# A token mix split between ScalarE and VectorE, constant products ahead of x, and a new order of the work

## The chip, the cores and the metric

The kernel runs on one core of one Trainium2 chip. The metric is the device time of one execution in microseconds. Of the kernel before, three runs gave a median of 220.98 us (220.45 to 222.88).

## The reference

An input x of 8 sequences, 512 tokens and 128 channels goes through two blocks of two layers each. Every layer adds its result to its input and normalises over the channels: `x = layernorm(x + layer(x))`, four norms in all (norm1 to norm4 below).

- Layer 1 is a gated state space layer: two projections of x to 256 inner channels (x_proj and z), a causal convolution with 4 taps over the tokens and a SiLU, a decay and an input gate from further products, a linear recurrence over the tokens, the gate with SiLU(z), and a product back to 128 channels.
- Layer 2 is a product with rounded (fp8) x and weights, and a bias.
- Layer 3 is attention at each token position across the 8 sequences: logits from squared distances of queries and keys, a softmax, a product with the values.
- Layer 4, which the change touches, mixes each token with the one before it in its sequence (zero before the first):

```
x_prev = concatenate([zeros, x[:, :-1, :]])
xr = mu_r * x + (1.0 - mu_r) * x_prev
xk = mu_k * x + (1.0 - mu_k) * x_prev
out = sigmoid(xr @ W_r) * (square(relu(xk @ W_k)) @ W_v)
```

## The kernel before

Everything lies with its channels on the 128 partitions. The 4096 tokens are cut into 8 chunks of 512 columns, each with 64 tokens of each of the 8 sequences, so the recurrence goes from chunk to chunk. The whole activation stays in SBUF. Each step of the computation is a small function of a chunk number (`project`, `conv_silu`, `scan`, `norm1` and so on), written once for the engine that does it.

The order of the work is written out by hand: each engine has a `pipeline(...)` call with a place number for every step and chunk, and issues its steps in the order of these numbers. Engines wait for each other by semaphores only, so a step that waits holds up all that stands behind it on its engine. Eight numbers belong to chunks 0 to 7; `None` means that the chunk does not take this step. In the same way PE's results are put in seven rotating PSUM banks by the digits of the string BANKS; the step `take` waits until the bank's last reader is done.

How a norm is made: ScalarE squares the columns (`square1` to `square4`, L628), PE multiplies the squares with the constant matrix `mean_w` (`var1` to `var4`), ScalarE takes logarithm and exponential to get the inverse deviation (`inv_std`, L639 and L641), VectorE multiplies (`norm1` to `norm4`; L949 is norm4). This comes in two forms. For a chunk c under `SPREAD[n]` it is done in strips: PE makes four 32-partition strips of 128 columns each (eight records in the trace), ScalarE works on 128 columns instead of 512, and two DMAs on SP's queue (`keep_rstd`, L259, and `spread_rstd`, L265) write the rows to DRAM and read them back to all partitions. For the other chunks PE makes the full 128x512 result and nothing is transferred. SPREAD = (4, 6, 6, 5) makes 21 norms in strips.

ScalarE's functions come from tables. The helper `table(name)` issues a table load (L545 to L551) where the table that a step needs isn't the one loaded: keep_z and conv_silu need silu, steps needs softplus, sigmoids needs sigmoid, inv_std and softmax_exp need the table with logarithm and exponential, and the tanh of sigmoid_gates and gate_sigmoid is taken from silu or sigmoid, whichever is loaded, else from sigmoid. Squares, copies and Identity need none. Thus the number of loads follows from ScalarE's written order.

At the start SP issues the weights for the projection, then x of the first two chunks in one DMA (L230), then the rest; ScalarE's queue issues the identity and the small vectors. PE begins with `turn_rows`, which needs the identity, and then `project` of chunk 0, which needs x. VectorE fills some constants, `mean_w` among them (L723).

Layer 4 before: when norm3 of a chunk is done, VectorE makes `difference` (L922, x_prev - x into `x_diff`, a tile shared with `sq`), then `mix_k` and `mix_r` (L930, L935), each difference * (1 - mu) + x. PE multiplies (`mix_keys`, `mix_gate`), ScalarE does `relu_squared` and `gate_sigmoid`, PE `mix_values`, VectorE `gate_values` and `sum4`, PE `centre4`, and norm4 and `store` end the chunk.

## Time and profile before

| | |
|---|---|
| median of 3 runs | 220.98 us |
| profiled execution, its own time | 222.41 us |
| its span | 220.6 us |
| PE busy | 203.0 us, 1635 matmul records |
| VectorE busy | 189.3 us, 332 instructions |
| ScalarE busy | 175.0 us, 305 instructions, 25 of them table loads |
| DMA | 15.86 MB |

The profile is one execution of the program. Its span runs from the first to the last instruction; the execution's own time holds a little more around it. "Busy" is the time in which at least one instruction of the engine runs. A float32 product leaves two matmul records. All steps of PE have line L293, the helper that records a matmul, so they are told apart by their tiles: `xT,w_in` is a projection of x, `silu_z,mean_w` a variance, `c_gate,w` the queries or keys. PEld is the weight load ahead of a matmul.

### The profile page before, as it was taken

The numbers are of one execution on the slowest core, as the hardware profiler recorded it, in microseconds if no ns is written. First come the engines' busy times: TensorE is split into PE (matmuls) and PEld (weight loads), VectorE is DVE, ScalarE is ACT, GpSimd is POOL, SyncE is SP. The second block draws the span as 40 slices with busy tenths as digits, with TensorE's granted clock in tenths as the row PEclk, the third lists the DMA queues.
The fourth block names the chain that finished last, engine by engine and source line by source line (L and its number), as shares of the span: only waits on it lengthen the run. The fifth ranks groups of instructions, "written<-read, shape, count | busy, mean of one in ns | idle before, by whom it ended". The sixth has DMA issues, their size and how long they took to land.

```text
span 220.6 us, 4259 instructions
## 1 busy us (share of the span) xinstructions
PE 203.0 (92%) x1635; PEld 99.0 (45%) x1640; DVE 189.3 (86%) x332; ACT 175.0 (79%) x305; POOL 0.2 (0%) x4
## 2 busy tenths in 40 slices
PE   2999999999999999999796998989999999999990
PEld 1354444444444444443332456446766555443320
DVE  4199999999979999999999989998689987599734
ACT  2476589781798999989577787777979999989982
POOL 0000000000000000000000000000000000000000
PEclk9999999999999999999999799999999999999999
DMA  5940003600050042014301113001111200312445
GB/s 154 369 151 0 0 4 99 190 0 0 27 166 2 1 121 70 0 52 143 97 0 48 51 49 84 17 3 48 51 51 51 76 26 3 97 49 49 143 143 190
DMA packets 16204, 15.86 MB, mean 72 GB/s; under 512 B 1300, under 2 KB 12200, under 8 KB 16184
## 3 DMA queue, kind: packets, MB, share of 16 engines
q1 hardware_dynamic: 15896, 15.51, 22.2%
q8 instruction: 13, 0.21, 0.4%
q10 hardware_dynamic: 288, 0.08, 0.2%
q14 instruction: 7, 0.06, 0.1%
HBM read 13.41 MB, written 2.17 MB: 71 GB/s over the span
## 4 chain that ended last, share of the span: by engine, by line
PE 62%; DVE 13%; ACT 13%; DMA 8%; issue 1%; SPq 0%; DVEq 0%
PE psum L293 62%; DMA silu_z<-norm_rows_kept 5%; DMA xT<-x_t 2%; ACT silu_z L628 2%; ACT xconv L682 2%; DMA norm_rows_kept<-silu_z 1%; ACT decay L680 1%; DVE c_gate L881 1%; DVE xconv L850 1%; ACT silu_z L639 1%; ACT silu_z L641 1%; DVE c_gate L949 1%; ACT L551 1%; DVE state L822 1%; DVE c_gate L876 1%
## 5 line engine op out<-in xcount | busy, mean ns | idle before, releaser
L293 PE MATMUL psum<-xconv,comb 128*128 128x512 f32 x64 | 28.7, 599 | 0.0
L293 PE MATMUL psum<-xT,w_in 128*128 128x512 f32 (+1 forms) x56 | 27.1, 627 | 1.3 <-DMA xT<-x_t 1.3
L793 DVE SCALAR_TENSOR_TENSOR state<-xp,vec,state 128x512 f32<-128x512 f32 x30 | 20.5, 746 | 5.6 <-ACT state L578 5.5
L293 PE MATMUL psum<-silu_z,mean_w 128*32 128x128 f32 (+1 forms) x190 | 20.8, 324 | 3.2 <-ACT silu_z L628 2.9
L293 PE MATMUL psum<-xT,decay 128*128 128x512 f32 x48 | 21.2, 596 | 0.0
L293 PE MATMUL psum<-c_gate,w 128*128 128x512 f32 x32 | 18.1, 673 | 1.0 <-DVE c_gate L881 0.9
L822 DVE TENSOR_TENSOR_SCAN state<-decay,state 128x1024 f32<-128x1024 f32 x8 | 18.3, 2292 | 0.3
L639 ACT ACTIVATE silu_z<-psum,eps 128x128 f32<-128x128 f32 (+1 forms) x32 | 15.1, 471 | 3.9 <-PE psum L293 3.8
L293 PEld LDWEIGHTS psum<-xconv,comb 128*128 128x128 f32 x64 | 11.8, 190 | 14.2 <-issue 13.0
L293 PEld LDWEIGHTS psum<-xT,w_in 128*128 128x128 f32 x56 | 11.0, 208 | 14.1 <-issue 13.6
L293 PE MATMUL psum<-xconv,w 128*128 128x512 f32 x32 | 16.7, 609 | 0.4 <-DVE xconv L930 0.3
L293 PEld LDWEIGHTS psum<-silu_z,mean_w 128*32 128x32 f32 (+1 forms) x190 | 7.0, 118 | 19.5 <-ACT silu_z L628 11.9
L293 PE MATMUL psum<-state,w 128*128 128x512 f32 x32 | 15.5, 605 | 0.0
L293 PE MATMUL psum<-decay,w 128*128 128x512 bf16 (+1 forms) x35 | 13.7, 480 | 1.4 <-DVE decay L872 1.0
L293 PEld LDWEIGHTS psum<-xT,decay 128*128 128x128 f32 x48 | 9.0, 188 | 12.1 <-issue 12.1
L641 ACT ACTIVATE silu_z<-silu_z 128x128 f32<-128x128 f32 (+1 forms) x32 | 13.4, 420 | 1.0
L605 ACT ACTIVATE decay<-psum,vec 128x512 f32<-128x512 f32 x16 | 10.3, 687 | 2.7 <-PE psum L293 2.6
L595 ACT ACTIVATE xconv<-psum,vec 128x512 f32<-128x512 f32 x6 | 4.1, 688 | 9.5 <-PE psum L293 9.5
L628 ACT ACTIVATE silu_z<-psum 128x512 f32<-128x512 f32 x16 | 9.4, 587 | 2.7 <-PE psum L293 2.7
L577 ACT ACTIVATE xp<-psum 128x512 f32<-128x512 f32 x10 | 6.0, 604 | 6.6 <-PE psum L293 6.6
L838 DVE SCALAR_TENSOR_TENSOR state<-xconv,four_d,state 128x512 f32<-128x512 f32 x16 | 11.2, 744 | 0.0
L798 DVE SCALAR_TENSOR_TENSOR state<-b_gate,xconv 128x1024 f32<-128x1024 f32 x8 | 9.7, 1215 | 1.6 <-DMA c_gate<-gate_rows_kept 1.6
(119 smaller groups left out, 396.3 us busy)
## 6 DMA issues: line engine op xcount, KB each, us to landing
silu_z<-norm_rows_kept SPq DMA_DIRECT2D x21, 256.0 KB, 3.3
b_gate<-gate_rows_kept SPq DMA_DIRECT2D x8, 256.0 KB, 3.3
c_gate<-gate_rows_kept SPq DMA_DIRECT2D x8, 256.0 KB, 3.8
out_t<-c_gate SPq DMA_DIRECT2D x8, 256.0 KB, 2.2
xT<-x_t SPq DMA_DIRECT2D x1, 1536.0 KB, 8.5
w<-weights SPq DMA_DIRECT2D x1, 576.0 KB, 9.1
xT<-x_t SPq DMA_DIRECT2D x1, 512.0 KB, 4.7
w<-weights SPq DMA_DIRECT2D x1, 512.0 KB, 5.0
```

The lines of the kernel that those rows point to most:

```text
L293: return nc.tensor.matmul(out, lhs_t, rhs, start=first, stop=last, skip_group_check=open_group)
L577: nc.scalar.activation(here[:, h, :, HALO:], in_chunk(source), ACT.Copy).then_inc(xp_kept, 1)
L595: nc.scalar.activation(xconv[:, c, h, :], psum_of("conv", c, h), ACT.Silu, bias=vec[:, V_CONV_B + h:V_CONV_B + h + 1]).then_inc(xconv_done, 1)
L605: nc.scalar.activation(decay[:, c, h, :], psum_of("dt", c, h), ACT.Softplus, bias=vec[:, V_B_DT + h:V_B_DT + h + 1]).then_inc(dt_sum, 1)
L628: nc.scalar.activation(sq[c], source, ACT.Square).then_inc(sq_done[n], 1)
L639: nc.scalar.activation(out, var, ACT.Ln, bias=eps[:, 0:1]).then_inc(var_read[n], 1)
L641: nc.scalar.activation(out, out, ACT.Exp, scale=-0.5).then_inc(rstd_done[n], 1)
L682: nc.scalar.activation(k_act[c], k_relu[c], ACT.Square).then_inc(kact_done, 1)
L793: stt(out=part, in0=xp[:, at % 2, h, :, tap:tap + SPAN], scalar=vec[:, col:col + 1], in1=part, op0=ALU.mult, op1=ALU.add).then_inc(after, 1)
L798: stt(out=state[:, c], in0=b_gate[:, c % 2, :].unsqueeze(1).broadcast_to([P, HALVES, CHUNK]), scalar=1.0, in1=xconv[:, c], op0=ALU.add, op ...
L822: nc.vector.tensor_tensor_scan(flat, decay[:, c, :, :].rearrange("p h n -> p (h n)"), flat, 0.0, ALU.mult, ALU.subtract).then_inc(scan_don ...
L838: last = stt(out=g, in0=xconv[:, c, h, :], scalar=four_d[:, h:h + 1], in1=g, op0=ALU.mult, op1=ALU.add)
```

## The change

- The mix of layer 4: `difference` goes. ScalarE gets two new steps per chunk, `share_k` and `share_r`: each scales the neighbour, x_prev * (1 - mu), into the tile of xk or xr. VectorE's `mix_k` and `mix_r` then compute x * mu + that tile, in place. In chunk 0 a small instruction more writes the first column.
- PE multiplies the constant `mean_w` with itself nine times (WARM) before anything else, into a bank that is later overwritten. VectorE fills `mean_w` first, and a semaphore `warm_made` tells PE.
- The DMA of the first x is halved: SP loads sequences 4 to 7, and ScalarE's queue sequences 0 to 3, ahead of the identity and the vectors.
- SPREAD becomes (5, 6, 6, 6): norm1 of chunk 4 and norm4 of chunk 5 are made in strips too, 23 in all.
- The written order of all four engines and the bank string are new. Three of the orders stand here in full or in part (the rest is left out).

```diff
@@ -34,7 +34,8 @@
 EPS = 1e-5
 FP8_MAX = 448.0
 MASKED = 1e30
-SPREAD = (4, 6, 6, 5)
+WARM = 9
+SPREAD = (5, 6, 6, 6)
 
 
...
@@ -145,7 +146,7 @@
         step8 = k_ = k_relu = tiles(decay, 0)
         quant = [t.bitcast(BF16)[:, 0:CHUNK] for t in tiles(decay, 1)]
         k_sq = xr = tiles(decay, 1)
-        sq = x_diff = tiles(silu_z, 0)
+        sq = tiles(silu_z, 0)
         rstd = tiles(silu_z, 1)
         rstd_rows = [t[:, 0:P] for t in sq]
         x2 = result = [c_gate[:, c, :] for c in range(CHUNKS)]
...
-            sp.dma_start(whole[:, :, first], x_in[:, :, first]).then_inc(x_first, 16)
+            sp.dma_start(whole[:, SEQS // 2:, first], x_in[:, SEQS // 2:, first]).then_inc(x_first, 16)
...
+            pipeline((keep_rstd1, (8, 16, 20, 24, 25, None, None, None)),
+                     (spread_rstd1, (9, 18, 23, 27, 28, None, None, None)),
+                     (keep_rstd2, (19, 26, 30, 34, 36, 37, None, None)),
+                     (spread_rstd2, (22, 29, 32, 35, 38, 39, None, None)),
+                     (keep_rstd3, (31, 40, 41, 44, 47, 50, None, None)),
+                     (spread_rstd3, (33, 42, 43, 46, 49, 52, None, None)),
+                     (keep_rstd4, (45, 53, 54, 56, 60, 61, None, None)),
+                     (spread_rstd4, (48, 55, 57, 59, 62, 64, None, None)),
...
+            pe.wait_ge(warm_made, 1)
+            for _ in range(WARM):
+                mm(bank[0][:, 0:P], mean_w[:, :], mean_w[:, :])
...
-            pipeline((turn_rows, (0,)), (fold, (3,)), (convolve_x, (None, None, 7, 15, 16, None, None, None)),
-                     (project, (1, 2, None, None, None, 5, 6, 8)), (project_z, (18, 23, 24, 28, 33, 34, 39, 40)),
...
+            pipeline((turn_rows, (0,)), (fold, (4,)), (convolve_x, (None, None, 9, 15, 23, None, None, None)),
+                     (project, (1, 2, None, None, None, 5, 6, 16)), (project_z, (11, 20, 21, 24, 29, 41, 42, 43)),
+                     (prepare, (3,)), (dt_product, (8, 13, 14, 18, 26, 30, 33, 34)),
+                     (gate_means, (7, 10, 12, 17, 25, 27, 28, 35)), (out_proj, (19, 31, 32, 37, 44, 48, 54, 65)),
+                     (var1, (22, 36, 38, 45, 50, 55, 56, 66)), (ffn, (39, 52, 58, 69, 72, 78, 82, 93)),
+                     (var2, (40, 53, 62, 74, 81, 83, 91, 97)), (queries, (47, 63, 68, 87, 92, 98, 113, 119)),
+                     (keys, (46, 60, 70, 86, 96, 100, 102, 121)), (values, (49, 61, 79, 89, 99, 106, 115, 124)),
+                     (scores, (51, 67, 73, 95, 101, 111, 122, 133)), (turn, (57, 75, 85, 105, 112, 126, 130, 139)),
+                     (attend, (59, 80, 88, 108, 117, 129, 134, 142)), (var3, (64, 90, 94, 116, 123, 135, 138, 150)),
+                     (mix_keys, (71, 107, 110, 127, 136, 145, 147, 157)),
+                     (mix_gate, (76, 104, 109, 128, 140, 144, 146, 158)),
+                     (mix_values, (77, 114, 120, 131, 143, 148, 151, 160)),
+                     (centre4, (84, 118, 125, 137, 152, 153, 155, 161)),
+                     (var4, (103, 132, 141, 149, 154, 156, 159, 162)))
...
+            x_in = x_t.rearrange("p (b l) -> p b l", b=SEQS)
+            first = slice(0, 2 * SPAN)
+            act.dma_start(whole[:, 0:SEQS // 2, first], x_in[:, 0:SEQS // 2, first]).then_inc(x_first, 16)
...
+            def share(c, tile, which, done):
+
+                act.wait_ge(x3_done, c + 1)
+                at, skip_first = c * SPAN, int(c == 0)
+                part = in_chunk(tile[c])
+                if skip_first:
+                    nc.scalar.activation(part[:, :, 0:1], whole[:, :, 0:1], ACT.Identity, scale=0.0)
+                nc.scalar.activation(part[:, :, skip_first:], whole[:, :, at + skip_first - 1:at + SPAN - 1], ACT.Identity,
+                                     scale=one_minus_mu[:, which:which + 1]).then_inc(done, 1)
+
+            def share_k(c):
+                share(c, xk, 1, before_k)
+
+            def share_r(c):
+                share(c, xr, 0, before_r)
+
...
-            pipeline((keep_x, (0, 1, None, None, None, 3, 5, 7)), (keep_z, (21, 28, 34, 35, 43, 44, 49, 51)),
-                     (conv_silu, (2, 4, 6, 17, 18, 20, 23, 33)), (steps, (9, 13, 14, 24, 26, 27, 36, 37)),
-                     (sigmoid_gates, (8, 10, 11, 19, 22, 30, 32, 45)), (sigmoids, (12, 15, 16, 25, 29, 31, 38, 40)),
-                     (square1, (39, 41, 46, 48, 54, 57, 63, 96)), (inv_std1, (42, 47, 52, 53, 56, 61, 66, 98)),
-                     (rescale, (50, 55, 59, 62, 64, 68, 75, 101)), (square2, (58, 65, 69, 74, 79, 92, 103, 126)),
-                     (inv_std2, (60, 67, 71, 77, 81, 94, 109, 130)),
-                     (keep_queries, (72, 78, 83, 87, 95, 107, 116, 133)),
-                     (keep_keys, (70, 76, 82, 86, 88, 105, 119, 138)),
-                     (keep_values, (73, 80, 84, 90, 112, 113, 121, 139)),
-                     (softmax_exp, (85, 89, 93, 100, 111, 122, 129, 146)),
-                     (keep_turned, (91, 97, 104, 108, 115, 128, 134, 150)),
-                     (square3, (99, 106, 114, 118, 124, 135, 145, 153)),
-                     (inv_std3, (102, 110, 117, 123, 127, 141, 151, 156)),
-                     (relu_squared, (120, 125, 137, 140, 143, 154, 159, 164)),
-                     (gate_sigmoid, (131, 132, 136, 148, 149, 161, 162, 165)),
-                     (square4, (142, 147, 155, 158, 163, 167, 168, 170)),
-                     (inv_std4, (144, 152, 157, 160, 166, 169, 171, 172)))
+            pipeline((share_k, (84, 119, 121, 144, 153, 167, 169, 179)),
+                     (share_r, (85, 117, 124, 145, 154, 166, 168, 181)),
+                     (keep_x, (0, 1, None, None, None, 3, 4, 19)), (keep_z, (15, 22, 26, 29, 37, 51, 52, 54)),
+                     (conv_silu, (2, 8, 9, 16, 25, 27, 30, 38)), (steps, (6, 12, 14, 20, 31, 36, 42, 43)),
+                     (sigmoid_gates, (5, 10, 11, 18, 28, 33, 35, 48)), (sigmoids, (7, 13, 17, 24, 34, 39, 45, 55)),
+                     (square1, (21, 40, 41, 46, 56, 64, 67, 79)), (inv_std1, (23, 44, 50, 61, 62, 68, 70, 82)),
+                     (rescale, (32, 53, 59, 75, 78, 80, 81, 100)), (square2, (47, 63, 71, 90, 92, 96, 104, 111)),
+                     (inv_std2, (49, 65, 74, 91, 97, 98, 108, 114)),
+                     (keep_queries, (57, 77, 86, 106, 112, 116, 137, 139)),
+                     (keep_keys, (58, 72, 87, 103, 113, 120, 122, 141)),
+                     (keep_values, (60, 83, 99, 115, 125, 126, 136, 146)),
+                     (softmax_exp, (66, 88, 95, 118, 129, 140, 149, 159)),
+                     (keep_turned, (69, 93, 101, 123, 133, 148, 155, 162)),
+                     (square3, (73, 102, 107, 128, 138, 152, 158, 170)),
+                     (inv_std3, (76, 109, 110, 135, 143, 157, 161, 176)),
+                     (relu_squared, (89, 127, 131, 150, 160, 172, 174, 184)),
+                     (gate_sigmoid, (94, 130, 132, 151, 165, 171, 173, 185)),
+                     (square4, (105, 142, 147, 163, 177, 178, 183, 187)),
+                     (inv_std4, (134, 156, 164, 175, 180, 182, 186, 188)))
...
+            nc.vector.memset(mean_w[:, :], 1.0 / CHANNELS).then_inc(warm_made, 1)
...
-            def difference(c):
-                dve.wait_ge(x3_done, c + 1)
-                d = in_chunk(x_diff[c])
-                at, skip_first = c * SPAN, int(c == 0)
-                last = tt(d[:, :, skip_first:], whole[:, :, at + skip_first - 1:at + SPAN - 1],
-                          whole[:, :, at + skip_first:at + SPAN], ALU.subtract)
-                if skip_first:
-                    last = ts(d[:, :, 0:1], whole[:, :, 0:1], -1.0, None, ALU.mult)
-                last.then_inc(diff_done, 1)
-
             def mix_k(c):
-                dve.wait_ge(diff_done, c + 1)
-                stt(out=in_chunk(xk[c]), in0=in_chunk(x_diff[c]), scalar=one_minus_mu[:, 1:2], in1=x_chunks[:, c],
+                dve.wait_ge(before_k, c + 1)
+                stt(out=in_chunk(xk[c]), in0=x_chunks[:, c], scalar=vec[:, V_MU_K:V_MU_K + 1], in1=in_chunk(xk[c]),
                     op0=ALU.mult, op1=ALU.add).then_inc(xk_done, 1)
 
             def mix_r(c):
-                dve.wait_ge(diff_done, c + 1)
-                stt(out=in_chunk(xr[c]), in0=in_chunk(x_diff[c]), scalar=one_minus_mu[:, 0:1], in1=x_chunks[:, c],
+                dve.wait_ge(before_r, c + 1)
+                stt(out=in_chunk(xr[c]), in0=x_chunks[:, c], scalar=vec[:, V_MU_R:V_MU_R + 1], in1=in_chunk(xr[c]),
...
+                     (norm3, (97, 139, 140, 159, 167, 177, 178, 190)),
+                     (mix_k, (103, 145, 146, 162, 170, 180, 182, 191)),
+                     (mix_r, (104, 141, 148, 163, 174, 179, 181, 192)),
+                     (gate_values, (120, 152, 156, 168, 183, 185, 188, 195)),
+                     (sum4, (121, 153, 157, 169, 184, 186, 189, 196)),
+                     (norm4, (165, 187, 193, 194, 197, 198, 199, 200)))
```

## Rows read from the trace of the kernel before

**Rows 1.** The page, busy time of each engine (share of the span, instructions).
```profile
PE 203.0 (92%) x1635; PEld 99.0 (45%) x1640; DVE 189.3 (86%) x332; ACT 175.0 (79%) x305; POOL 0.2 (0%) x4
```
**Rows 2.** The page, the chain that ended last, shares of the span by engine.
```profile
PE 62%; DVE 13%; ACT 13%; DMA 8%; issue 1%; SPq 0%; DVEq 0%
```
**Rows 3.** Timeline of the start: start us, us, engine, line, operation.
```profile
0.93 0.17 DVE L723 MEMSET mean_w<- 128x128 f32 x1
1.19 0.68 SPq L230 DMA_DIRECT2D xT<-x_t  x1
...
3.61 1.20 PE L293 MATMUL psum<-const,w_in 128*128 128x128 f32 x4 [3.61 <-DMA const<-constants]
...
6.06 6.31 PE L293 MATMUL psum<-xT,w_in 128*128 128x512 f32 x8 [1.25 <-DMA xT<-x_t]
...
8.23 0.60 ACT L577 ACTIVATE xp<-psum 128x512 f32<-128x512 f32 x1 [5.30 <-PE psum L293]
...
12.21 1.88 PE L293 MATMUL psum<-decay,state 128*128 128x512 f32 x4
```
**Rows 4.** Timeline of the end, PE, ScalarE and VectorE.
```profile
212.68 2.27 PE L293 MATMUL psum<-silu_z,mean_w 128*128 128x512 f32 x4
...
214.99 0.69 ACT L639 ACTIVATE silu_z<-psum,eps 128x512 f32<-128x512 f32 x1
215.42 2.48 DVE L949 TENSOR_TENSOR c_gate<-psum,silu_z 128x512 f32<-128x512 f32 x4 [3.76 <-DMA silu_z<-norm_rows_kept]
215.71 0.63 ACT L641 ACTIVATE silu_z<-silu_z 128x512 f32<-128x512 f32 x1
```
**Rows 5.** The waits: who waited for whom, us in total, times, longest us.
```profile
PEld psum L293 <- ACT silu_z L628: 11.9, 14, 1.6
```
**Rows 6.** ScalarE by stretches: A:B, its length, busy (instructions), granted PE clock, DMA.
```profile
8.23:216.34 208.11, 173.71 (x304) 0.99 0.20 62
8.23:105.00 96.77, 79.20 (x125) 1.00 0.22 69
105.00:216.34 111.34, 94.51 (x179) 0.98 0.18 56
165.00:216.34 51.34, 48.45 (x89) 1.00 0.22 69
```
**Rows 7.** Timeline of PE near 120.
```profile
119.18 0.82 PE L293 MATMUL psum<-decay,w 128*128 128x512 bf16 x3 [0.99 <-DVE decay L872]
120.37 3.60 PE L293 MATMUL psum<-c_gate,w 128*128 128x512 f32 x4 [0.37 <-DVE c_gate L881]
```
**Rows 8.** All engines in two stretches, PE first; behind POOL the granted clock.
```profile
6.00:12.20 6.20, 6.14 (x8) 2.60 (x9) 1.80 (x3) 3.32 (x7) 0.00 (x0) 1.00 1.05 376
122.00:124.00 2.00, 2.00 (x7) 0.44 (x9) 2.00 (x6) 1.27 (x2) 0.00 (x0) 0.50 0.39 130
```
**Rows 9.** Groups by line and shape: count, busy us, mean ns, idle before.
```profile
L293 PE MATMUL psum<-silu_z,mean_w 128*32 128x128 f32 x168 | 8.9, 285 | 1.6 <-ACT silu_z L628 1.6
...
L922 DVE TENSOR_TENSOR silu_z<-xT 128x512 f32<-128x512 f32 x7 | 4.8, 688 | 0.1
```
**Rows 10.** Timeline of ScalarE, two stretches.
```profile
115.02 0.70 ACT L651 ACTIVATE xconv<-xconv,inv_scale 128x512 f32<-128x512 f32 x1
115.63 0.58 ACT L628 ACTIVATE silu_z<-psum 128x512 f32<-128x512 f32 x1
...
184.60 1.28 ACT L551 ACT_TABLE_LOAD   x1
185.90 0.37 ACT L639 ACTIVATE silu_z<-psum,eps 128x128 f32<-128x128 f32 x1
186.29 0.31 ACT L641 ACTIVATE silu_z<-silu_z 128x128 f32<-128x128 f32 x1
```
**Rows 11.** The chain of waits in order of time, near its end.
```profile
209.89 1.56 DMA norm_rows_kept<-silu_z
...
211.47 3.92 DMA silu_z<-norm_rows_kept
```

More of the change, by code:

```diff
@@ L171, in build @@
             sem(n) for n in ("x_first", "x_rest", "small_in", "z_in", "ident_in", "vec_in", "comb_in", "weights_in"))
-        filled = sem("filled")
+        filled, warm_made = sem("filled"), sem("warm_made")
         rows_ready, rows_made, diagonals_made, folds_ready, folds_made, conv_ready = (
@@ L204, in build @@
             sem(n) for n in ("turned_ready", "turned_done", "att_ready", "y3_done", "x3_done"))
-        diff_done, xk_done, xr_done, fk_ready, relu_done, kact_done = (
-            sem(n) for n in ("diff_done", "xk_done", "xr_done", "fk_ready", "relu_done", "kact_done"))
+        before_k, before_r, xk_done, xr_done, fk_ready, relu_done, kact_done = (
+            sem(n) for n in ("before_k", "before_r", "xk_done", "xr_done", "fk_ready", "relu_done", "kact_done"))
         fr_ready, r_done, fv_ready, rv_done, y4_done, cen_ready, out_done, stored = (
@@ L331, in convolve_x @@
                 if c == 0:
-                    pe.wait_ge(x_first, 16)
+                    pe.wait_ge(x_first, 32)
                 if c > 1:
@@ L722, in _ @@
             nc.vector.memset(sixteenth[:, :], 1.0 / STATE)
-            nc.vector.memset(mean_w[:, :], 1.0 / CHANNELS)
             nc.vector.memset(half_w[:, :], 0.5)
```

63 lines of the change are left out of this document (18 added, 45 removed).

## The prediction

> **What bounds the kernel now.** The reading starts with the busy times [rows 1]: TensorE (PE) works 203.0 of 220.6 us, VectorE 189.3, ScalarE 175.0. The chain of waits by engine [rows 2] has PE for 62% of the span, so PE is the first bound, VectorE and ScalarE take 13% each. The timeline of the start [rows 3] has the first product on x at 6.06, when x has landed. The timeline of the end [rows 4] has PE's last product over at 214.95 (212.68 + 2.27), then 1.4 us of ScalarE, norm4 and the last store: 5.65 us behind PE. So 220.6 = 6.06 + PE busy 201.8 (203.0 less the 1.20 before x) + idle within + 5.65, which leaves 7.1 us idle within. In the waits [rows 5] PE's weight loads waited longest, 11.9 us, for ScalarE's squares (L628): PE is full, and what it waits for is ScalarE. That engine's own stretches [rows 6] show 173.7 us of work in the 208.1 between 8.23 and 216.34: 34.4 us idle, of which 17.6 lie before 105 and 16.8 behind it, but only 2.9 in the last 51 us.
>
> Two places run slow. The eight product records on x at the start take 6.31 us, but the next four of that width, at 12.21, take 1.88, a spacing of 0.43 [rows 3]. Four at 120.37 take 3.60, a spacing of 0.86, and there the granted clock reads 0.50, the 1.2 GHz level, up to 124 [rows 7, 8]. The clock column reads 1.00 for the start [rows 8], but eight records fill 6.31 us only if nearly all stand 0.86 apart, the spacing of 1.2 GHz, and I go by that. The slow pace at the start follows on a PE nearly idle and ends under unbroken products; the drop at 120 follows on a wait of 0.99 us [rows 7] and ends under unbroken products too.
>
> **The change, part by part.**
>
> Start. VectorE's fill of mean_w is moved to the front (0.93, 0.17 us [rows 3]), so PE can begin its 9 constant products near 1.05. A float32 product leaves two records: 18 records of 128 columns. The four at 3.61, at the slow pace, take 1.20 us [rows 3], 0.22 to 0.25 each, so the 18 last 3.9 to 4.5 us, to 5.0 to 5.5. Behind them in PE's queue is turn_rows (0.5 to 0.9 us), which waits for the identity; that DMA now stands behind half of x on ScalarE's queue and lands about 0.45 us later, hidden under the constants. So the first product on x starts at 5.6 to 6.4, about 5.9 instead of 6.06. keep_rows moves back by the same 1.1 us; the fold that needs it now stands behind prepare, which covers it. x itself: half is now issued first on ScalarE's queue, about as early as w_in on SP's, some 0.5 us before the 1.19 of now [rows 3], and SP's own half has half the descriptors. That is worth 0 to 0.7 us of arrival, and nothing at PE, since PE is then busy with constants and turn_rows. The Trainium skill (Trainium Kernel Development and Optimization, the list ahead of Best Practices) says that DMAs issued from several engines share the same 16 DMA engines and save only issue time; by that x would land half a microsecond earlier at most, and the sum is the same.
>
> What the constants buy is the pace: PE has then worked nearly unbroken from 1.05. Eight records at 0.86 instead of 0.43 cost 3.4 us. If all run fast the gain is 3.4; if the slow stretch stays, as its place may differ from run to run, 0. I take 3.0, nearer the full gain, because both slow stretches of the trace ended while PE worked unbroken, after some 3.6 and 6 us of it [rows 3, 7], and some 5 us of products now precede x. The Trainium skill (TensorE: Matmul & The Clock Gate, on the warm-up) calls the number of slow products variable from run to run and the whole penalty under 1% of a typical span; 1% here would be 2.2 us, the trace has 3.4, and the trace decides.
>
> Norms in strips. norm1 of chunk 4 and norm4 of chunk 5 join the 21. A strip norm takes PE 0.42 us (8 records of 8.9 / 168 [rows 9]) and a whole one two records at 0.43: 0.9 us less for two. ScalarE's logarithm and exponential go from 0.69 + 0.63 [rows 4] to 0.37 + 0.31 [rows 10]: 1.3 less for two. Each puts a DMA round trip in (1.56 + 3.92 us in the chain's last one [rows 11]). For norm4 of chunk 5 ScalarE has some 7.8 us of other work in the new order before the last inv_std4, so the trip is covered. And the wait of the present end goes: now norm4 of chunks 4 to 7 start only at 215.42, when chunk 4's strip has come back, so that chunk 7 starts at 217.2 (215.42 + 3 x 0.60) although it was ready at 216.36 [rows 4]. 0.9 us less behind PE: 4.8.
>
> Token mix. VectorE loses eight differences of 0.69 us [rows 9], some 5 us as its works overlap a little, and mix_k, mix_r keep their price. VectorE goes to 184, no bound. ScalarE gains 16 scalings of 128x512 with a scale from SBUF; the nearest row is the rescale L651, 0.70 us long and 0.61 to the next start [rows 10]: 9.8 us, and 0.3 for two tiny columns of chunk 0. On the path of a chunk the difference (0.69) is replaced by a scaling (0.70) on another engine: no gain per chunk, but the mix now stands in ScalarE's queue. At the end share_k of chunk 7 waits for norm3, and behind it stand inv_std4 of chunk 4, share_r, inv_std4 of chunk 5, relu and gate: work that frees stores waits with it.
>
> Table loads. This is the largest term, and the diff doesn't say it. Walking ScalarE's written order through table() gives 24 changes of table now (25 loads with the first) and 35 in the new order: 11 more, seven of them before inv_std1 of chunk 3. A load takes 1.28 us, 1.30 from its start to the next work [rows 10]: 14.3 us. The Trainium skill (ScalarE: Activation LUTs, "What ACT_TABLE_LOAD costs") adds 1.38 us of drain to the load, 2.66 per switch: by that 29.3 us, and ScalarE alone would end near 222. The trace has no such drain: the load starts at 184.60 without idle time before it, and the next work at 185.90 [rows 10]; so that rule gets no chance here.
>
> ScalarE in all: 173.7 + 9.8 + 0.3 + 14.3 - 1.3 = 196.8 us.
>
> The clock drop at 120 costs 3.60 - 1.88 = 1.7 us [rows 3, 7]. It is an accident of gaps that the new order will have elsewhere or not: 0 to 1.7, I take 0.9.
>
> **The sum.** PE: 5.9 + (201.8 - 0.9 - 3.0 - 0.9 = 197.0) + 4.8 = 207.7 us plus its idle time within. ScalarE: its first work comes 2.17 us behind the first product now [rows 3], two slow records less in the new one, so at 7.2; 7.2 + 196.8 + 3.4 (216.34 to the end is 4.26, less 0.9) = 207.4 plus its idle time. Two engines stand at the same floor. PE's idle was 7.1 when ScalarE had 34.4 to spare; the span stays under 220.6 as long as ScalarE idles less than 13.2. In the stages it fits narrowly: seven loads (9.1) go into 17.6 idle before 105, and 9.8 + 0.3 + 5.2 - 1.3 = 14.0 into 16.8 behind it [rows 6]. I take 9 us of idle, between 7.1 and 13.2 and nearer the lower, since out_proj and the attention of early chunks are drawn forward and mix the stages: **216.7 us** of span. The median of the runs stood 0.4 above the profiled span (220.98 to 220.6; the profiled execution's own time was 222.41), so **217.1**.
>
> **Rivals.**
> - Forecast, 0.45: both floors plus 7.5 to 10.7 us idle: 215.5 to 218.8 in the runs.
> - Everything fits, 0.10: pace 3.4, no drop, idle 7: 5.9 + 195.8 + 4.8 + 7 = 213.5, some 212 to 215.5 in the runs.
> - Nothing measurable, 0.27: the pace at the start doesn't change (3.0 back), or ScalarE's fullness eats it: PE 210.7 + 9 = 219.7, 220.1 in the runs. For: the clock's rise can't be proved from one trace. Against: PE is kept at work nearly 5 us ahead of x.
> - Slower, 0.18: ScalarE becomes the bound. Place: its queue from the attention on, where 16 scalings stand between squares that PE waits for (already 11.9 us [rows 5]) and where it idled only 2.9 us in the last 51 [rows 6]. It decides from 13.2 us of idle on; if it keeps half of its present 34.4, 207.4 + 17.2 = 224.6, 225 in the runs. For: PE and ScalarE can't both be filled to 96% easily in queues that serve each other in order. Against: the added loads lie mostly where it was idle.
> - That the strips or the differences don't come out as said I give nothing: the counts follow from the code.
>
> A change under 1% (218.8 to 223.2) can't be told from none here. Faster by more: 0.45 + 0.10 = 0.55; same 0.27; slower 0.18. For 8 in 10 the range runs from 212.0 to 223.5, which leaves out some of the slower case and the best ends.
>
> **What would show it.** Start: the records on x spaced 0.43 and starting near 5.9; if spaced 0.86, the pace term is wrong. ScalarE: busy near 198 (196.8 and the first load), 36 loads, 16 scalings of about 700 ns; a share over 92% with idle under 13 us. VectorE busy near 184. PE busy near 198 from its first x product, and idle within of 9 us; waits for L628 over 15 us mean the slower rival. The end: last norm4 right behind the last exponential. A busy ScalarE far from 196.8, or an end over 6 us behind PE, would make the prediction wrong.

## The result: slower by 3.6%, and outside the range

| | before | changed |
|---|---|---|
| median of the runs, same chip | 221.93 us (4 runs, 220.45 to 223.06) | 229.62 us (4 runs, 229.41 to 230.14) |
| profiled span | 220.6 | 228.4 (own time 230.14) |
| ratio | | 1.0361, 95% interval 1.0296 to 1.0426 |

The forecast was 217.1 us with a range of 212.0 to 223.5. Each ratio here leaves out runs in the chip's slower state, of which the median of a_var2 below holds two (its other two runs took 229.67 and 231.04 us). The page of the changed kernel: busy times, chain by engine, and four groups.

```profile
PE 204.5 (90%) x1664; PEld 100.9 (44%) x1670; DVE 184.8 (81%) x323; ACT 196.7 (86%) x334; POOL 0.2 (0%) x4
...
PE 42%; ACT 38%; DVE 11%; DMA 6%; issue 2%; SPq 1%; ACTq 0%; DVEq 0%
...
L558 ACT ACT_TABLE_LOAD x13 | 16.7, 1283 | 0.2
...
L648 ACT ACTIVATE silu_z<-psum,eps 128x128 f32<-128x128 f32 (+1 forms) x32 | 14.6, 455 | 2.2 <-PE psum L294 2.0
...
L560 ACT ACT_TABLE_LOAD x9 | 11.5, 1283 | 0.2
```

Against [rows 1], ScalarE has risen from 175.0 to 196.7 us and VectorE fallen from 189.3 to 184.8, both as forecast. In the chain [rows 2] ScalarE has gone from 13% to 38% and PE from 62% to 42%: the end now hangs on ScalarE at many places where it hung on PE.

The timeline of the start and of the end of the changed kernel:

```profile
1.05 4.21 PE L294 MATMUL psum<-mean_w 128*128 128x128 f32 x18 [1.05 <-DVE mean_w L742]
...
5.40 0.85 PE L294 MATMUL psum<-const,w_in 128*128 128x128 f32 x4
6.08 3.60 PE L294 MATMUL psum<-xT,w_in 128*128 128x512 f32 x8
...
7.28 0.60 ACT L586 ACTIVATE xp<-psum 128x512 f32<-128x512 f32 x1 [3.75 <-DMA vec<-vectors]
...
223.84 0.69 ACT L648 ACTIVATE silu_z<-psum,eps 128x512 f32<-128x512 f32 x1 [1.22 <-PE psum L294]
224.56 0.63 ACT L650 ACTIVATE silu_z<-silu_z 128x512 f32<-128x512 f32 x1
225.22 0.69 DVE L966 TENSOR_TENSOR c_gate<-psum,silu_z 128x512 f32<-128x512 f32 x1 [1.48 <-ACT silu_z L650]
```

The first product on x starts at 6.08, and its eight records take 3.60 us where they took 6.31 [rows 3]. PE's last product is over at 223.82 (it keeps ScalarE waiting until 223.84), 4.6 us before the end. So both ends are as forecast, and what is lost is lost between them. All engines by stretches (A:B, its length, PE, weight loads, VectorE, ScalarE busy; behind POOL the granted clock). The kernel before:

```profile
8.00:150.00 142.00, 135.86 (x879) 63.34 (x881) 132.50 (x221) 112.48 (x190) 0.00 (x0) 0.99 0.20 63
...
90.00:120.00 30.00, 26.77 (x113) 10.46 (x112) 29.12 (x46) 25.22 (x45) 0.00 (x0) 1.00 0.20 62
...
105.00:150.00 45.00, 38.89 (x508) 19.74 (x504) 42.26 (x87) 33.28 (x65) 0.00 (x0) 0.96 0.15 46
150.00:216.34 66.34, 64.00 (x752) 33.81 (x752) 52.82 (x101) 61.23 (x114) 0.00 (x0) 1.00 0.20 63
160.00:216.34 56.34, 54.06 (x563) 27.18 (x563) 45.35 (x86) 52.16 (x97) 0.00 (x0) 1.00 0.22 67
```

The changed kernel:

```profile
8.00:150.00 142.00, 133.31 (x855) 61.94 (x859) 137.13 (x229) 123.51 (x204) 0.00 (x0) 1.00 0.21 62
...
90.00:120.00 30.00, 24.37 (x190) 11.15 (x192) 28.33 (x45) 24.87 (x43) 0.00 (x0) 1.00 0.16 47
...
150.00:180.00 30.00, 28.97 (x409) 16.72 (x408) 17.46 (x37) 29.51 (x56) 0.00 (x0) 1.00 0.12 37
...
150.00:225.20 75.20, 64.41 (x785) 33.35 (x784) 45.45 (x88) 71.16 (x129) 0.00 (x0) 0.98 0.23 71
161.00:225.20 64.20, 53.46 (x657) 26.91 (x656) 39.11 (x75) 60.47 (x109) 0.00 (x0) 0.97 0.21 66
...
7.28:225.20 217.92, 198.43 (x1640) 95.68 (x1644) 183.30 (x316) 195.39 (x333) 0.00 (x0) 0.99 0.22 66
6.08:223.82 217.74, 199.63 (x1644) 96.25 (x1648) 183.36 (x316) 194.08 (x331) 0.00 (x0) 0.99 0.22 66
```

The reader should see three things. At 150 us both kernels have nearly the same busy time of PE ahead of them (64.0 and 64.4; of the latter some 1.5 us, 75.2 x 0.02, come from a slower clock), so more than half of the 2.7 us gained at the start is spent. PE falls back between 90 and 120, where it does 24.4 us instead of 26.8. The loss itself comes later: behind 150 the changed kernel takes 78.4 us (228.4 - 150) and the kernel before took 70.6. There ScalarE has 71.2 us of work instead of 61.2, and works 95% of the time up to 225.2. And VectorE, full to 150 (137 of 142), is only half used in the 30 us behind it (17.5).

### The profile page after: what moved, and what is told of

It reads as the page before. It is cut to its first block, busy times and chain, and to the rows that moved or that the text cites. A ratio compares the mean times of both kernels' runs of the same rounds, so it can differ in the third digit from the quotient of the medians.

```text
span 228.4 us, 4345 instructions
## 1 busy us (share of the span) xinstructions
PE 204.5 (90%) x1664; PEld 100.9 (44%) x1670; DVE 184.8 (81%) x323; ACT 196.7 (86%) x334; POOL 0.2 (0%) x4
## 4 chain that ended last, share of the span: by engine, by line
PE 42%; ACT 38%; DVE 11%; DMA 6%; issue 2%; SPq 1%; ACTq 0%; DVEq 0%
PE psum L294 42%; ACT silu_z L637 5%; ACT L560 4%; ACT silu_z L648 4%; ACT silu_z L650 4%; ACT L558 3%; DMA silu_z<-norm_rows_kept 3%; ACT xconv L707 2%; ACT decay L694 2%; DMA const<-constants 2%; ACT xconv L694 2%; ACT decay L705 2%; ACT state L712 2%; ACT state L685 1%; ACT xconv L676 1%
## 5 line engine op out<-in xcount | busy, mean ns | idle before, releaser
L294 PE MATMUL psum<-xT,w_in 128*128 128x512 f32 (+1 forms) x56 | 24.6, 576 | 0.6 <-ACT silu_z L595 0.6
L294 PE MATMUL psum<-silu_z,mean_w 128*32 128x128 f32 (+1 forms) x202 | 19.2, 314 | 6.4 <-ACT silu_z L637 6.4
L294 PE MATMUL psum<-xconv,w 128*128 128x512 f32 x32 | 17.6, 638 | 1.7 <-DVE xconv L947 1.6
L294 PE MATMUL psum<-decay,w 128*128 128x512 bf16 (+1 forms) x34 | 14.9, 526 | 4.2 <-DVE decay L952 3.1
L849 DVE TENSOR_TENSOR_SCAN state<-decay,state 128x1024 f32<-128x1024 f32 x8 | 18.3, 2292 | 0.3
L294 PE MATMUL psum<-c_gate,w 128*128 128x512 f32 x32 | 16.8, 618 | 0.6 <-DVE c_gate L908 0.3
L558 ACT ACT_TABLE_LOAD x13 | 16.7, 1283 | 0.2
L648 ACT ACTIVATE silu_z<-psum,eps 128x128 f32<-128x128 f32 (+1 forms) x32 | 14.6, 455 | 2.2 <-PE psum L294 2.0
L294 PEld LDWEIGHTS psum<-silu_z,mean_w 128*32 128x32 f32 (+1 forms) x202 | 6.6, 115 | 21.6 <-ACT silu_z L637 13.4
L294 PEld LDWEIGHTS psum<-xT,w_in 128*128 128x128 f32 x56 | 9.9, 190 | 12.1 <-issue 9.5
L650 ACT ACTIVATE silu_z<-silu_z 128x128 f32<-128x128 f32 (+1 forms) x32 | 12.8, 400 | 1.0
L958 DVE SCALAR_TENSOR_TENSOR state<-state,psum 128x512 f32<-128x512 f32 x8 | 5.5, 686 | 9.5 <-PE psum L294 7.4
L560 ACT ACT_TABLE_LOAD x9 | 11.5, 1283 | 0.2
```

The source lines that it names most:

```text
L294: return nc.tensor.matmul(out, lhs_t, rhs, start=first, stop=last, skip_group_check=open_group)
L558: nc.scalar.preload_act_table(ACT.Sigmoid)
L560: nc.scalar.preload_act_table_set("natural_log_exp_and_others")
L648: nc.scalar.activation(out, var, ACT.Ln, bias=eps[:, 0:1]).then_inc(var_read[n], 1)
L650: nc.scalar.activation(out, out, ACT.Exp, scale=-0.5).then_inc(rstd_done[n], 1)
L849: nc.vector.tensor_tensor_scan(flat, decay[:, c, :, :].rearrange("p h n -> p (h n)"), flat, 0.0, ALU.mult, ALU.subtract).then_inc(scan_don ...
```

## Experiments

**Theory A**: the start helps as forecast; the loss is ScalarE's added work, above all the scalings, in the last third. **Theory B**: the loss is in the new written order, by what it makes wait, whatever ScalarE's load. Some expectations name narrower forms: C, that a load costs its time even where ScalarE idles on the average; D, that it is waits of the late stage of the new order; E, that mending one wait only moves it; F, that ScalarE's queue sets the late pace. Ratios are to the kernel before on the same chip, with their 95% intervals.

**b_warm: the start alone.** Before, with the nine products:

```diff
+            pe.wait_ge(warm_made, 1)
+            for _ in range(WARM):
+                mm(bank[0][:, 0:P], mean_w[:, :], mean_w[:, :])
+            nc.vector.memset(mean_w[:, :], 1.0 / CHANNELS).then_inc(warm_made, 1)
```

> The kernel before with the nine constant products and the early fill of mean_w, nothing else. Theory A (the start term was right and passes through, since PE is the bound of this order): the eight records on x take 3.6 us instead of 6.3, and the whole is 2.5 to 3.4 us faster than before. Theory B (a gain at the start is taken up by later waits for ScalarE): the records are fast, but the whole is within 1 us of before.

218.78 us, ratio 0.9897 (0.9825 to 0.9970). PE's timeline at its start:

```profile
1.04 3.90 PE L294 MATMUL psum<-mean_w 128*128 128x128 f32 x18 [1.04 <-DVE mean_w L721]
4.78 0.61 PE L294 MATMUL psum<-const,w_in 128*128 128x128 f32 x4
6.16 3.67 PE L294 MATMUL psum<-xT,w_in 128*128 128x512 f32 x8 [0.78 <-DMA xT<-x_t]
```

The records on x stand 0.43 apart, and 2.3 of the 2.6 us that they give back reach the end.

**b_share: the token mix alone.** The old order, with the scalings of each chunk put where norm3 of that chunk ended in the trace of before (the `-` line stood in VectorE's list, the `+` lines stand in ScalarE's):

```diff
-                      (difference, (136, 143, 152, 161, 166, 179, 186, 194)),
+            pipeline((share_k, (113.5, 118.5, 126.5, 132.5, 136.5, 150.5, 154.5, 159.5)),
+                     (share_r, (118.6, 120.5, 126.6, 133.5, 137.5, 153.5, 155.5, 160.5)),
```

> The kernel before, in its own order, with the new token mix alone: each pair of scalings stands in ScalarE's order where norm3 of its chunk ended in the profile. Table loads stay 25, ScalarE's work grows by 10 us to 185, VectorE's falls by 5. Theory A (ScalarE's work is what costs, because it idled only 2.9 us in the last 51): 5 to 8 us slower than before. Theory B (the new order of the work costs, not the mix): within 2 us of before.

231.43 us, ratio 1.0450 (1.0377 to 1.0523). ScalarE's busy time rises by 9.3 us (184.3) and the kernel by some 10: one for one, more than Theory A said. The first scaling in ScalarE's timeline, and then all engines from 160 on:

```profile
159.83 0.71 ACT L685 ACTIVATE xconv<-xT,one_minus_mu 128x504 f32<-128x504 f32 x1
...
160.00:223.50 63.50, 54.73 (x539) 25.98 (x526) 39.13 (x72) 59.88 (x109) 0.00 (x0) 0.97 0.19 60
```

ScalarE had 52.2 us to do in 56.3 there, and has 59.9 in 63.5. The scalings themselves waited only 0.6 us in all for norm3, so it isn't that they block the queue. A part of the 10 us is the clock: the mean granted clock of three of the four runs was 0.977 to 0.978, against 0.989 to 0.994 in the kernel before, and length times what is missing to 1.00 makes that about 5 us lost instead of 2.

**b_warm_pool: what VectorE's relief is worth.** b_warm with the difference on GpSimd, so VectorE loses its 5 us and ScalarE gains nothing:

```diff
+        @block.gpsimd
+            def difference(c):
+                pool.wait_ge(x3_done, c + 1)
+                last = nc.gpsimd.tensor_tensor(d[:, :, skip_first:], ...)
```

> The kernel before with the nine constant products and the difference of the token mix on GpSimd, which has no other work. VectorE's work falls by 5 us to 184, ScalarE's stays. If VectorE's time counts in this order: 1 to 3 us faster than with the constant products alone (218.8). If PE's order sets the pace, within 1 us. If GpSimd takes well over 1.5 us for a difference, it stands in the path of each chunk: 1 to 4 us slower.

218.84 us, ratio 0.9876 (0.9821 to 0.9931), beside b_warm's 0.9897: no difference. VectorE falls to 185.0, and each difference takes 1.14 us instead of 0.69 and harms nobody. So it is not the detour of the mix over another engine as such that cost b_share its time, which leaves the work added to ScalarE's queue, and the relief of VectorE buys nothing here.

**a_diff: the other half undone.** The changed kernel, with the difference back on VectorE and ScalarE's scalings gone:

```diff
-            pipeline((share_k, ...), (share_r, ...),
+                     (difference, (102.5, 140.5, 145.5, 161.5, 169.5, 178.5, 180.5, 190.5)),
```

> The changed kernel in its new order, with the difference on VectorE again and no scalings on ScalarE. ScalarE's work falls by 10 us to 186.5. Theory A: 6 to 9 us come back, 221 to 224 us. Theory B (the order costs): 228 to 230 us, as the changed kernel.

230.19 us, ratio 1.0418 (1.0340 to 1.0495). Nothing comes back, though ScalarE does 8.9 us less (187.8). That is Theory B, and it stands against b_share: the scalings cost 10 us in the old order and nothing in the new one.

**a_cold: the changed kernel without its constant products.**

```diff
-            pe.wait_ge(warm_made, 1)
-            for _ in range(WARM):
-                mm(bank[0][:, 0:P], mean_w[:, :], mean_w[:, :])
```

> The changed kernel without the nine constant products. If the gain at the start reaches the end there, 2.5 to 3.5 us slower than the changed kernel (232 to 233). If it is absorbed because ScalarE, not PE, sets the end, under 1 us slower.

232.26 us, ratio 1.0494 (1.0425 to 1.0563); spans 230.6 and 228.4. The start's gain, 2.2 us by the spans and 2.9 by the ratios, reaches the end in the new order too.

**b_loads_early and b_loads_late: what a table load costs.** The kernel before with loads of the table that is loaded already, seven in the first third of ScalarE's order, four in its second half:

```diff
+            pipeline((again, (10.5, 16.5, 22.5, 28.5, 34.5, 40.5, 48.5,)),     early
+            pipeline((again, (88.5, 100.5, 140.5, 157.5,)),                    late
```

> The kernel before with seven additional loads of the table that is loaded anyway, spread over the first third of ScalarE's order (behind its places 10, 16, 22, 28, 34, 40 and 48): 9.1 us more work there, where 17.6 us idle lie before 105. Theory A (idle time takes loads): under 2 us slower. Theory C (idle time is not at the right places, so a load holds up what PE waits for): 4 to 9 us slower.

> The kernel before with four additional loads in the later part of ScalarE's order (behind places 88, 100, 140 and 157): 5.2 us more work. Two stand where ScalarE idles 14 us, two where it idles 2.9 in 51. Theory A: the two last count in full, 2.6 us slower. Theory C: all four, 5.2 us slower.

Early: 225.23, ratio 1.0202 (1.0123 to 1.0280), 4.6 us for 9.1 us of loads put where ScalarE idled 17.6 [rows 6]. Late: 226.82, ratio 1.0284 (1.0161 to 1.0407), 6.2 us for 5.2. The intervals are wide, 2.7 to 6.1 us and 3.6 to 9.0. Both are slower by more than a fit into the idle time allows: an engine's idle time in a queue served in order is not room.

**b_nogl and a_nogl, b_noloads and a_noloads: ScalarE emptied.** First exp in place of tanh in the gate (6 and 10 loads fewer), then no loads but the first, with SiLU in place of the functions that need another table. What these kernels and a_diff_nogl compute is not the layer; only their time counts:

```diff
-                nc.scalar.activation(r[c], psum_of("fr", c), ACT.Tanh, scale=0.5)
+                nc.scalar.activation(r[c], psum_of("fr", c), ACT.Exp, scale=0.5)       nogl
-                if loaded[0] != name: ...
+                pass                                                                   noloads
-                ... ACT.Softplus / ACT.Sigmoid / ACT.Ln / ACT.Exp
+                ... ACT.Silu                                                           noloads
```

> The same in the kernel before: an exponential in place of the tanh of the gate, six table loads fewer (7.8 us of ScalarE's work, all in the last 50 us). If ScalarE already sets the end of the kernel before, 4 to 7 us faster; if PE does, under 2 us faster.

> The changed kernel with an exponential in place of the tanh in gate_sigmoid, so that its gate is another function of the same cost and ten table loads fall away (13 us of ScalarE's work, all from chunk 0's gate on). Theory A (ScalarE's load sets the end): 8 to 12 us faster than the changed kernel, 218 to 222. Theory B (waits between the engines in the new order): at most 4 us faster.

> The same in the kernel before: no table load but the first, 31 us less of ScalarE's work, values that mean nothing. PE is the bound of that order, so 1 to 5 us faster than before, 216 to 220.

> The changed kernel without any table load but the first: softplus, sigmoid, logarithm and exponential are all computed as SiLU, which costs the same, so its values mean nothing. 45 us of ScalarE's work fall away. If the loads are what the new order lost by, it ends at 212 to 216, at or under the kernel before without loads. If the order loses by other waits, 220 or more.

| | us | ratio | ScalarE busy |
|---|---|---|---|
| b_nogl | 220.34 | 0.9998 (0.9954 to 1.0042) | 167.1 |
| b_noloads | 220.79 | 0.9983 (0.9933 to 1.0033) | 144.8 |
| a_nogl | 229.02 | 1.0365 (1.0289 to 1.0440) | 184.4 |
| a_noloads | 226.71 | 1.0294 (1.0235 to 1.0353) | 152.5 |

In the old order 30 us less of ScalarE change nothing, where 1 to 5 had been expected: it is bound by PE, and ScalarE only costs once it is fuller than it was. In the new order 44 us less give back 0.7% by the ratios, some 1.5 us with overlapping intervals, and a_noloads, though ScalarE has 22.5 us less to do in it than in the kernel before, is still 2.9% slower than that. Since its start is 2.3 us better, the order costs some 9 us (6.5 + 2.3) even so. "Order" stands here for all that a_noloads keeps: the places in the four lists, the bank string, the two new strips and the mix by way of ScalarE. The clock isn't what it loses by: in two of its runs the mean granted clock was 0.999, and they took 225.7 and 225.8 us. a_noloads by stretches, and then b_noloads:

```profile
90.00:120.00 30.00, 24.60 (x192) 11.25 (x192) 28.41 (x46) 17.89 (x38) 0.00 (x0) 1.00 0.17 50
...
180.00:200.00 20.00, 16.55 (x292) 9.55 (x282) 13.78 (x32) 16.67 (x36) 0.00 (x0) 1.00 0.21 66
```

```profile
90.00:120.00 30.00, 26.75 (x114) 10.45 (x112) 28.87 (x46) 18.68 (x38) 0.00 (x0) 1.00 0.19 62
...
180.00:200.00 20.00, 19.75 (x190) 9.63 (x188) 16.42 (x30) 15.56 (x33) 0.00 (x0) 1.00 0.17 54
```

PE loses 2.2 us between 90 and 120 and 3.2 between 180 and 200 against the old order, with much the same work of ScalarE in each stretch.

**a_diff_nogl: both reliefs at once.** a_diff with the gate's exp.

```diff
-                nc.scalar.activation(r[c], psum_of("fr", c), ACT.Tanh, scale=0.5)
+                nc.scalar.activation(r[c], psum_of("fr", c), ACT.Exp, scale=0.5)
```

> The changed kernel in its new order with the difference on VectorE and an exponential for the gate's tanh (its gate is another function): ScalarE's work is 23 us less than in the changed kernel, at 174, less than before. Theory D (the new order loses by waits of its own, whatever ScalarE has to do; each of the two removals alone gave under 1 us): still 225 us or more. Theory A (each removal alone fell short because the other load was still there): 216 to 220.

228.46 us, ratio 1.0375 (1.0324 to 1.0426), with ScalarE at 175.7, its time before the change. So the new order is enough for the whole loss, with neither the scalings nor more work on ScalarE than before.

**a_diff_late, a_late: one late wait.** VectorE serves its list in order. In the new one norm3 of chunks 5 and 6 stand behind sum3 of chunk 7 (L916, waits for the attention). a_diff, VectorE late:

```profile
198.70 0.75 DVE L916 SCALAR_TENSOR_TENSOR state<-psum,centred_bias,c_gate 128x512 f32<-128x512 f32 x1 [3.24 <-PE psum L294]
199.37 1.28 DVE L925 TENSOR_TENSOR xT<-state,silu_z 128x512 f32<-128x512 f32 x2
```

Both are put ahead of it, chunk 5 without a strip so that it needn't wait for one. a_diff_late puts the difference and the mix of chunk 5 ahead as well; a_late keeps the scalings and moves norm3 alone:

```diff
-                      (norm3, (97, 139, 140, 159, 167, 177, 178, 190)),
+                      (norm3, (97, 139, 140, 159, 167, 175.2, 175.8, 190)),
-SPREAD = (5, 6, 6, 6)
+SPREAD = (5, 6, 5, 6)
```

> The changed kernel with the difference on VectorE, and the one late wait of VectorE mended: norm3 of chunk 5 whole instead of in strips, and it, its difference and its mix, and norm3 of chunk 6, ahead of sum3 of chunk 7, for which VectorE idled 3.2 us at 195.5. Theory D (late waits of the order set the end when ScalarE doesn't): 2 to 4 us faster than the kernel with the difference alone (230.2), 226 to 228. Theory A: under 1 us.

> The changed kernel, scalings kept, with norm3 of chunk 5 whole and norm3 of chunks 5 and 6 ahead of sum3 of chunk 7 on VectorE. With the difference on VectorE the like of it gave 2.6 us. Here the scalings of chunks 5 and 6 start at 200.9 in ScalarE's queue without waiting. Theory F (in the changed kernel ScalarE's queue sets the late pace): under 1 us. Theory D: 2 to 3 us.

a_diff_late: 227.61 us, ratio 1.0334 (1.0289 to 1.0378), faster than a_diff by 2.6 us in the medians and 1.9 by the ratios, whose intervals overlap a little: the wait probably cost that much. a_late: 231.36, ratio 1.0482 (1.0411 to 1.0554), not faster than the changed kernel, and slower than a_diff_late by 1.5%, with intervals clear of each other. Its VectorE and then its ScalarE, late:

```profile
197.44 0.69 DVE L943 TENSOR_TENSOR xT<-state,silu_z 128x512 f32<-128x512 f32 x1
199.08 0.69 DVE L943 TENSOR_TENSOR xT<-state,silu_z 128x512 f32<-128x512 f32 x1 [0.95 <-ACT silu_z L650]
...
203.18 0.75 DVE L952 SCALAR_TENSOR_TENSOR decay<-xT,vec,decay 128x512 f32<-128x512 f32 x1 [1.65 <-ACT decay L694]
...
200.63 1.28 ACT L558 ACT_TABLE_LOAD   x1
201.93 0.60 ACT L712 ACTIVATE state<-psum 128x512 f32<-128x512 f32 x1
202.42 0.72 ACT L694 ACTIVATE decay<-xT,one_minus_mu 128x512 f32<-128x512 f32 x1
```

norm3 of chunk 5 is done 2.5 us earlier, but the mix that it feeds starts at 203.18, because the scaling stands in ScalarE's list behind a load and the gate's tanh (L712). That fits F: with the mix on ScalarE, its list sets the late pace, and without it VectorE's. As the two runs differ in the place of chunk 5's mix too, it is read from the rows and not shown by the times alone.

**a_var2, a_var2_late: one early wait.** var2 of chunks 0 and 1 follow their ffn at once on PE; one to three other products are put between, and each product keeps its bank. a_var2_late has both mends, without the scalings.

```diff
-                      (var2, (40, 53, 62, 74, 81, 83, 91, 97)),
+                      (var2, (41.5, 54.5, 62, 74, 81, 83, 91, 97)),
```

> The changed kernel with two products moved in PE's order alone: var2 of chunks 0 and 1 stood directly behind ffn of the same chunk, whose result must first go through VectorE (sum2) and ScalarE (square2), and PE idled 1.58 us at 96.6 and 2.36 us at 116.8 for them. Now one to three other products stand between. Theory D (the written order of PE leaves too little between products that depend on each other): PE's waits there shrink to under 1 us together, and 2 to 4 us come back. Rival E (VectorE is full from 8 to 150 us, so PE's idle time there costs nothing): within 1 us of the changed kernel.

> The changed kernel with the difference on VectorE, var2 of chunks 0 and 1 moved, and the late norm3 mended. With the difference and the late mending it was 227.6. Theory D: 224 to 225.5. Rival E: 227 to 228.

a_var2: 232.22 us, ratio 1.0429 (1.0322 to 1.0535). PE's busy time between 90 and 120 rises from 24.4 to 25.9 and falls between 120 and 150 from 26.9 to 25.1. a_var2_late: 228.94, ratio 1.0374 (1.0288 to 1.0460), no better than a_diff_late. The wait moves and nothing is gained (E).

**b_strips, b_warm4: the strips.** The two new strips in the old order; and in b_warm one strip fewer than before, norm4 of chunk 4.

```diff
-SPREAD = (4, 6, 6, 5)
+SPREAD = (5, 6, 6, 6)        b_strips; b_warm4 has (4, 6, 6, 4)
-                     (keep_rstd4, (47, 51, 53, 54, 58, None, None, None)),
+                     (keep_rstd4, (47, 51, 53, 54, 58, 61.3, None, None)),        b_strips
+                     (keep_rstd4, (47, 51, 53, 54, None, None, None, None)),      b_warm4
```

> The kernel before with norm1 of chunk 4 and norm4 of chunk 5 in strips, nothing else: 0.9 us less of PE, 1.3 less of ScalarE, two DMA round trips. The last one starts when inv_std4 of chunk 5 is done near 213 and lands 5.5 us later at 218.5, where chunk 5's norm4 now starts at 216: the end moves by 1 to 3 us, 221.5 to 224. If the saved work counts and the trip doesn't: 219.5 to 221.

> The kernel before with the nine constant products, and norm4 of chunk 4 whole instead of in strips, so that no DMA round trip stands before the last four norm4 (VectorE idled 3.8 us for it). PE and ScalarE get 0.4 and 0.6 us more. 0.2 to 1 us faster than the kernel with the constant products alone (218.8); not slower than it by over 0.5 if the round trip was what held the end.

b_strips: 223.89, ratio 1.0149 (1.0084 to 1.0215). VectorE's end:

```profile
214.31 0.69 DVE L949 TENSOR_TENSOR c_gate<-psum,silu_z 128x512 f32<-128x512 f32 x1 [3.93 <-DMA silu_z<-norm_rows_kept]
217.59 1.89 DVE L949 TENSOR_TENSOR c_gate<-psum,silu_z 128x512 f32<-128x512 f32 x3 [2.59 <-DMA silu_z<-norm_rows_kept]
```

The last three norm4, which had started at 215.42 as four with chunk 4 [rows 4], wait for chunk 5's strip to 217.59. b_warm4 takes the last trip away: 218.38 us, ratio 0.9857 (0.9805 to 0.9909). It is the fastest kernel run here, 1.4% under the kernel before, though against b_warm the intervals overlap.

## Why the prediction was wrong, step by step

- **Start, right.** 6.08 for 5.9, records 0.43 apart, eight in 3.60 us: 2.7 us given back for 3.0. The Trainium skill (TensorE: Matmul & The Clock Gate, Part 1) puts the warm-up penalty under 1% of a typical span; the runs stand about at that bound: 2.3 us or 1.0% in b_warm, with an interval of 0.3 to 1.8%, and 1.0 to 1.3% between a_cold and the changed kernel.
- **Table loads, right.** 36 loads of 1283 ns, and ScalarE at 196.7 where 196.8 and the first load made 198. The Trainium skill (ScalarE: Activation LUTs, "What ACT_TABLE_LOAD costs") adds a drain of 1.38 us to the load at every switch; the trace disagrees, as the load at 200.63 in a_late has no idle time ahead of it, ends at 201.91, and the next work starts at 201.93.
- **Scalings and VectorE, right.** Sixteen scalings, fourteen of them with a mean of 731 ns and the two of chunk 0 at 0.70 us; VectorE 184.8 for 184.
- **The end, right.** 4.6 us behind PE for 4.8. That the strip of norm4 costs nothing held in the new order, where the last norm waits for ScalarE's exponential (225.22 above); b_strips shows that this depends on the order: two strips cost about 3 us in the old one.
- **The clock's drop, missed.** 0.9 us were taken off. The changed kernel has its own at 203.4 to 206.8, after PE had waited 2.38 us, and the mean clocks say that as much is lost as before: what a stretch loses is its length times what the mean is short of 1.00, so 45 x 0.04 = 1.8 us between 105 and 150 before, and 64.2 x 0.03 = 1.9 behind 161 in the changed one. With the 0.3 of the start that is 1.2 of the 2.4 us by which PE's busy time (199.4 from x on: 204.5 less the 5.06 ahead of it) exceeds the 197.0 of the sum. The other 1.2 I can't place; ends of products are modelled.
- **The idle time, wrong, and this is the step that failed.** The sum needed PE's idle time; 9 us were taken and 18.3 measured (228.4 - 6.08 - 199.4 - 4.6). ScalarE's was 22.5 (217.92 - 195.39), against the 13.2 from which the slower rival decides. 9.3 of the 11.7 us by which the span missed lie here, and 2.4 in PE's busy time; start and end cancel. The median missed by 12.5: the prediction added 0.4 to its span, and here the median stood 1.2 above it. That 0.4 came from one execution, which was itself 1.4 us slower than its median.

What made 9 us look safe was a fit by stage: 14.0 us of new work into 16.8 idle behind 105. That stage was cut in the wrong place. norm3 in the trace of before, first for chunk 0, and then in the changed kernel for chunk 0 and for chunks 1 and 2:

```profile
160.08 0.68 DVE L916 TENSOR_TENSOR xT<-state,silu_z 128x512 f32<-128x512 f32 x1
```

```profile
134.30 0.69 DVE L943 TENSOR_TENSOR xT<-state,silu_z 128x512 f32<-128x512 f32 x1
...
161.06 1.33 DVE L943 TENSOR_TENSOR xT<-state,silu_z 128x512 f32<-128x512 f32 x2 [3.37 <-DMA silu_z<-norm_rows_kept]
```

norm3 of chunk 0, which every scaling waits for, comes at 160.08 before, so in the old order all sixteen fall behind it; and of those 16.8 us, 11.7 lie between 105 and 150 (33.28 of 45). From 160 on ScalarE idled 4.2 us (52.16 of 56.34). In the new order fourteen of the sixteen still start behind 162, since only chunk 0's norm3 was drawn forward (to 134.30; chunks 1 and 2 come at 161.06). From 161 ScalarE has 60.5 us to do instead of 52.2, and the span from there is 64.2 instead of 56.3: 8.3 us more of work, 7.9 more of time. b_share shows the same in the old order. The row "2.9 in the last 51" [rows 6] was in the prediction, as an argument for the slower rival; it should have been the bound of the sum. This fit is one way to see the loss, not the whole cause: a_diff takes the scalings away again and gets nothing back. The prediction's other reason for few idle us, that the new order mixes the stages, failed as well: a_diff_nogl has the new order with ScalarE's work at its old 175.7 us, and is 3.7% slower than before. That a fit into idle time is too kind even where the idle time is there, b_loads_early shows (4.6 us for 9.1 of loads in 17.6 idle).

**The rivals.** The slower one, at 0.18, named the engine and the place. Its price was 225 and the measured time 229.6. Its sign in the waits was off: the weight loads' wait for the squares was to pass 15 us and is 13.4 (11.9 before [rows 5]); waits had spread to others. The waits of the changed kernel:

```profile
PEld psum L294 <- ACT silu_z L637: 13.4, 12, 2.9
DVE state L958 <- PE psum L294: 7.4, 4, 3.1
PE psum L294 <- ACT silu_z L637: 6.4, 6, 2.4
PEld psum L294 <- DVE decay L952: 6.1, 6, 3.2
DVE state L934 <- PE psum L294: 4.8, 3, 3.3
DVE xT L943 <- DMA silu_z<-norm_rows_kept: 4.1, 2, 3.4
```

Behind the start, the longest single ones are VectorE and PE waiting for each other through the attention and the mix, 3.1 to 3.3 us, and VectorE at 161.06 waiting 3.4 us for the strips of norm3; no rival had them. And no rival was that the new order is slow by itself. The prediction took its effect as a mixing of the stages that helps, from the engines' totals alone.

**What is shown.** Two causes, each enough for most of the loss, and taking away one alone gives almost nothing. First, ScalarE's late work: 10 us for the scalings in the old order, 6 for four loads. Second, the new order: some 9 us with ScalarE emptied. Together they cost 10 against b_warm (1.0361 / 0.9897 = 1.047), not 19. How the second looks in the rows, which isn't yet a proof of how it works: VectorE's last scan comes at 117.64 instead of 134.62 (before, then changed):

```profile
134.62 2.29 DVE L822 TENSOR_TENSOR_SCAN state<-decay,state 128x1024 f32<-128x1024 f32 x1
```

```profile
117.64 2.29 DVE L849 TENSOR_TENSOR_SCAN state<-decay,state 128x1024 f32<-128x1024 f32 x1
```

So the early stages are drawn forward and VectorE is full to 150; norm2 of chunks 3 to 7, which opens their attention, then comes in a bunch (148.0, 152.8, 153.6, 155.5 and 164.0; before 136.8, 140.2, 151.3, 162.1, 175.6), and norm3 of the last four falls behind (188.90, twice near 200, 212.44, for 179.70, 192.79, 197.37, 201.28). From there attention and mix of several chunks run through the three engines at once in chains of short steps, with VectorE at 17.5 of 30 us.

**What stays open.** Of the order's 9 us, some 2 are found (norm3 behind sum3 of chunk 7), and not clear of the noise. The rest is in no single wait that was tried: a_var2 moved one and gained nothing. Whether it is the bunching itself or the sum of many short distances between dependent products wasn't settled; an order that draws fewer chunks forward wasn't tried. Nor were the new bank string and the two strips taken out of the new order by themselves.

## What to carry to other kernels

When work moves to an engine with idle time, find in the trace the instruction that frees it, take the idle time only from there to the end, and don't count even that in full: here 16.8 us of idle time were 4.2 where the work could run, and 9.1 us of loads spread over 17.6 of idle time cost 4.6. When a written order changes, the engines' totals say nothing of it; forecast it by the time of a few milestones per chunk, or give the case that the order itself is worse its own chance. Two reliefs that each give nothing don't acquit either suspect: test a suspect by adding it to the good kernel, too, not only by removing it from the bad one.

## What the runs showed of the hardware

- The 10 KB of vectors, issued at 1.76 on ScalarE's queue behind half of x and the identity, released their first readers at 7.2, 5.4 us later. ScalarE's first work waited for them till 7.28, when the product that it reads had been done since about 7.0 (6.08 and two records of 0.43, an estimate).
- GpSimd's float32 subtraction of 128x512 took 1.14 us beside VectorE's 0.69, and running it beside a VectorE busy for 185 us didn't slow the kernel.
- A load of the table that is already loaded takes as long as any other: the eleven added ones of b_loads_early and b_loads_late have the same mean, 1283 ns, as the kernel's own.
